# A selective scan whose B and C rows are partly broadcast by DMA, with part of the drive products on GpSimd

**Profiler page.** One profiled execution on the slowest core, in us unless ns is written; L12 is line 12 of the kernel. 1 busy time (PEld: TensorE's weight loads), 2 busy tenths in 40 slices (PEclk: granted clock), 3 DMA queues, 4 the chain that ended last, 5 costly groups with the idle time before them and its releaser, 6 DMA issues.

```text
span 1948.9 us, 25273 instructions
## 1 busy us (share of the span) xinstructions
PE 1449.9 (74%) x5768; PEld 772.1 (40%) x5768; DVE 1441.9 (74%) x2052; ACT 1040.0 (53%) x2097; POOL 810.5 (42%) x804
## 2 busy tenths in 40 slices
PE   8767667666667678666666666676759969999959
PEld 4433333333333334333333333333433328569732
DVE  1339999999999963499999999999445462831256
ACT  0656666666666645666666666666234433501124
POOL 0006667666667640266676666766400010000000
PEclk9989999999999999899999999999979986997779
DMA  6000000000000000000000000000100000001000
GB/s 253 1 0 1 1 1 1 1 2 1 1 1 1 0 1 0 1 1 1 1 1 1 2 1 1 1 2 1 46 1 1 1 0 1 1 1 40 1 1 24
DMA packets 3755, 19.16 MB, mean 10 GB/s; under 512 B 1369, under 2 KB 2393, under 8 KB 2649
## 3 DMA queue, kind: packets, MB, share of 16 engines
q1 hardware_dynamic: 3611, 17.60, 2.5%
HBM read 16.47 MB, written 1.13 MB: 9 GB/s over the span
## 4 chain that ended last, share of the span: by engine, by line
PE 34%; DVE 32%; issue 16%; ACT 9%; POOL 7%; DVEq 1%; POOLq 0%; DMA 0%; ACTq 0%
DVE big L1127 12%; DVE big L1153 10%; ACT psum L846 6%; POOL nb L289 5%; PE psum L355 5%; PE psum L661 3%; PE psum L405 2%; PE psum L466 2%; PE psum L481 2%; DVE big L1310 2%; PE psum L651 2%; PE psum L442 2%; PE psum L386 2%; PE psum L677 2%; PE psum L707 2%
## 5 line engine op out<-in xcount | busy, mean ns | idle before, releaser
L1153 DVE TENSOR_TENSOR_SCAN big<-psum,big 128x367 f32<-128x367 f32 x768 | 700.6, 944 | 5.0 <-ACT psum L846 3.4
L289 POOL TENSOR_TENSOR big<-big 128x367 f32<-128x367 f32 x384 | 390.7, 1020 | 416.2 <-DVE big L1153 397.3
L846 ACT ACTIVATE psum<-big,mw 128x367 f32<-128x367 f32 x776 | 440.6, 568 | 136.2 <-DVE big L1153 94.1
L289 POOL TENSOR_TENSOR nb<-big 128x367 f32<-128x367 f32 x384 | 363.2, 946 | 170.1 <-DVE big L1153 162.9
L386 PE MATMUL psum<-big,sel 128*128 128x367 bf16 x386 | 128.4, 333 | 338.0 <-DVE big L1127 332.3
L405 PE MATMUL psum<-nb,cst 128*128 128x367 f32 x768 | 279.0, 480 | 24.1 <-POOL nb L289 24.1
L405 PE MATMUL psum<-big,cst 128*128 128x367 f32 x768 | 283.0, 480 | 0.7
L853 ACT ACTIVATE big<-psum 128x367 f32<-128x367 f32 x386 | 183.3, 475 | 179.2 <-PE psum L393 104.1
L386 PEld LDWEIGHTS psum<-big,sel 128*128 128x128 bf16 x386 | 37.2, 96 | 527.7 <-DVE big L1127 517.3
L1127 DVE TENSOR_TENSOR big<-big,psum 128x734 f32<-128x734 f32 x192 | 172.2, 897 | 8.6 <-PE psum L386 6.1
L1127 DVE TENSOR_TENSOR big<-dtu,psum 128x734 f32<-128x734 f32 x192 | 172.2, 897 | 6.2 <-PE psum L386 5.8
(11 more groups left out here) (220 smaller groups left out, 2111.0 us busy)
## 6 DMA issues: line engine op xcount, KB each, us to landing
big<-in_x SPq DMA_DIRECT2D x4, 2176.0 KB, 18.5
mw<-in_mw SPq DMA_DIRECT2D x2, 852.0 KB, 17.9
big<-in_e SPq DMA_DIRECT2D x1, 1682.5 KB, 7.0
big<-in_e SPq DMA_DIRECT2D x1, 1364.0 KB, 6.6
out_h<-H SPq DMA_DIRECT2D x6, 183.5 KB, 1.9
big<-in_inp SPq DMA_DIRECT2D x1, 1024.0 KB, 16.5
big<-in_mphi SPq DMA_DIRECT2D x1, 768.0 KB, 10.6
big<-in_w SPq DMA_DIRECT2D x1, 289.1 KB
```

Source lines behind the costliest of these rows:

```text
L289: nc.gpsimd.tensor_tensor(prod[j % 4], HB[:, j, :], csb[n % 2], ALU.mult).then_inc(hc_done, 1)
L846: nc.scalar.activation(decay_bank(si, j), dt_[q][:, half * TC:(half + 1) * TC], ACT.Exp, scale=col(l, M_A + half * NS + n)).then_inc(da_re ...
L1153: nc.vector.tensor_tensor_scan(HB[:, j, :], decay_bank(si, j), dbu[n % 2][:, half * TC:(half + 1) * TC], 0.0 if first else HB[:, j, TC - 1 ...
```

**Old kernel.**

| what | value |
|---|---|
| median of three runs | 1957.78 us (1955.2 to 1958.08) |
| profiled execution | 1951.05 us, its span 1948.9 us |
| busy over the span | PE 74%, DVE 74%, ACT 53%, POOL 42% |
| 150 to 760 us (first layer's scan): busy | PE 424.94, DVE 566.98, ACT 384.10, POOL 390.31 us; TensorE clock 0.99 |
| 820 to 1440 us (second layer's scan): busy | PE 425.35, DVE 571.32, ACT 387.08, POOL 394.85 us; TensorE clock 0.99 |
| 1440 to 1949 us (all that follows): busy | PE 443.94, DVE 237.90, ACT 168.26, POOL 8.94 us; TensorE clock 0.85 |

**Computes.**

```python
ssm = einsum('btd,ed->bte', u, xproj_w)
dt_r, Bm, Cm = ssm[..., :R], ssm[..., R:R + N], ssm[..., R + N:]
dt = softplus(einsum('btr,dr->btd', dt_r, dtproj_w) + dtproj_b)
dA = exp(dt[..., None] * A)
dBu = (dt * u)[..., None] * Bm[:, :, None, :]
h = dA_t * h + dBu_t              # one step in t, for every d and n
y_t = einsum('bdn,bn->bd', h, C_t)
y = y + u * D_param
y = y * silu(gate)
```

**Modification.** The row C_n reaches all partitions by a DMA that reads one row of a small DRAM tensor 128 times, into a ring of six buffers; the chunk's 32 rows of B and C are stored there first. The seven even states from 2 to 14 get their row of B in the same way, and GpSimd forms dt*u*B for them. The other nine keep the matmul broadcast, now in fp32, with no residue to subtract, and VectorE's product. VectorE multiplies y by the gate straight from PSUM in two halves; there is no copy of y. One step of the softplus polynomial becomes a Square on ScalarE, the decays use four PSUM banks instead of three, the sums over n lag two states instead of one, and the loops over chunks are written out.

```diff
+VEC_DRIVEN = (0, 1, 3, 5, 7, 9, 11, 13, 15)
+POOL_DRIVEN = (2, 4, 6, 8, 10, 12, 14)
...
+        bc_rows = nc.dram_tensor("bc_rows", (3, 2 * NS, TC), fp32).ap()
...
+        def scan_sp(sp, l):
+            def save(S):
+                sp.wait_ge(pre_act, 3 * S + 1)
+                sp.dma_start(bc_rows[S % 3], ssm[S % 3][0:2 * NS, :]).then_inc(saved[S % 3], 16)
+            save(SLOTS * l)
+            for s in range(SLOTS):
+                S = SLOTS * l + s
+                sp.wait_ge(saved[S % 3], 16 * (S // 3 + 1))
+                for n in range(NS):
+                    if n in POOL_DRIVEN:
+                        g = NP * S + POOL_DRIVEN.index(n)
+                        if g >= 3:
+                            sp.wait_ge(pool_dbu, g - 2)
+                        sp.dma_start(bsb[g % 3], bc_rows[S % 3, n:n + 1, :].broadcast_to([128, TC])
+                                     ).then_inc(bload[g % 3], 16)
+                    g = NS * S + n
+                    if g >= 6:
+                        sp.wait_ge(hc_done, 2 * (g - 5))
+                    sp.dma_start(csb[g % 6], bc_rows[S % 3, NS + n:NS + n + 1, :]
+                                 .broadcast_to([128, TC])).then_inc(cload[g % 6], 16)
+                    if n == 8 and s + 1 < SLOTS:
+                        save(S + 1)
...
         def scan_pool(pool, l):
+            for s in range(SLOTS):
+                S = SLOTS * l + s
+                for n in range(NS):
+                    if n + 2 in POOL_DRIVEN:
+                        k = POOL_DRIVEN.index(n + 2)
+                        g = NP * S + k
+                        if k == 0:
+                            pool.wait_ge(pre_dve, PD * S + 4)
+                        pool.wait_ge(bload[g % 3], 16 * (g // 3 + 1))
+                        if g >= 2:
+                            S2, m = (S, n - 2) if k >= 2 else (S - 1, POOL_DRIVEN[k - 2])
+                            pool.wait_ge(scanned, 32 * S2 + 2 * m + 2)
+                        nc.gpsimd.tensor_tensor(
+                            dbup[g % 2].rearrange("p (h t) -> p h t", h=2),
+                            dtu[S % 2].rearrange("p (h t) -> p h t", h=2),
+                            bsb[g % 3].unsqueeze(1).broadcast_to([128, 2, TC]),
+                            ALU.mult).then_inc(pool_dbu, 1)
+                    g = NS * S + n
+                    pool.wait_ge(cload[g % 6], 16 * (g // 6 + 1))
+                    for half in range(2):
+                        j = 2 * n + half
+                        if 32 * S + j >= 4:
+                            pool.wait_ge(y_acc, 32 * S + j - 3)
+                        pool.wait_ge(scanned, 32 * S + j + 1)
+                        nc.gpsimd.tensor_tensor(prod[j % 4], HB[:, j, :], csb[g % 6],
                                                 ALU.mult).then_inc(hc_done, 1)
-                        if j == POOL_GATE_AT:
-                            pool.wait_ge(y_out, 2 * S + CR_YOUT)
-                            g = big1[:, ds((SLOTS + s) * UW, UW)]
-                            nc.gpsimd.tensor_tensor(g, g, y1, ALU.mult).then_inc(gated, 1)
...
+        def rep_b(pe, l, s, n):
+            S = SLOTS * l + s
+            g = NV * S + VEC_DRIVEN.index(n)
+            if g > 0:
+                pe.wait_ge(dbu_done, g)
+            if n == 0:
+                pe.wait_ge(pre_act, 3 * S + 1)
+            nc.tensor.matmul(bank(2), ident[:, n:n + 1].broadcast_to([128, 128]), ssm[S % 3],
+                             start=True, stop=True).then_inc(brep, 1)
...
-            if piece == 0:
-                nc.vector.tensor_tensor(res[lo], ssmf[lo], b[lo], ALU.subtract).then_inc(pre_dve, 1)
-            elif piece == 1:
-                nc.vector.tensor_tensor(res[hi], res[hi], b[hi], ALU.subtract).then_inc(pre_dve, 1)
-            elif piece == 2:
-                nc.vector.scalar_tensor_tensor(dt_[q], spl, -0.5 / LEAD ** 2, spl, ALU.add,
-                                               ALU.mult).then_inc(pre_dve, 1)
...
+        def gate_y(dve, S):
+            for half in range(2):
+                dve.wait_ge(y_acc, 32 * S + 31 + half)
+                at = (S % SLOTS) * UW + half * TC
+                g = SG[:, at:at + TC]
+                nc.vector.tensor_tensor(g, g, bank(half), ALU.mult).then_inc(gated, 1)
...
+                    if n in VEC_DRIVEN:
+                        g = NV * S + VEC_DRIVEN.index(n)
+                        dve.wait_ge(dbu_done, g + 1)
+                        driven = dbu[g % 2]
+                    else:
+                        g = NP * S + POOL_DRIVEN.index(n)
+                        dve.wait_ge(pool_dbu, g + 1)
+                        driven = dbup[g % 2]
+                    if 32 * S + j >= 32:
+                        dve.wait_ge(hc_done, 32 * S + j - 31)
                     nc.vector.tensor_tensor_scan(
+                        HB[:, j, :], decay_bank(j), driven[:, half * TC:(half + 1) * TC],
+                        0.0 if first else HB[:, j, TC - 1:TC], ALU.mult,
+                        ALU.add).then_inc(scanned, 1)
+                    if j == GATE_AT and s > 0:
+                        gate_y(dve, S - 1)
...
-        def copy_c(act, l, s, n):
-            act.wait_ge(crep, 193 * l + 16 * s + n + 1)
-            act.wait_ge(hc_done, 32 * (12 * l + s) + 2 * n - 2 + CR_HC)
-            nc.scalar.activation(csb[n % 2], bank(4), ACT.Identity).then_inc(ccopied, 1)
```

More of the change, by code:

```diff
@@ L41 @@
 SERIES_BELOW = 1.0 / 64
-PD = 7
+PD = 4
+VEC_DRIVEN = (0, 1, 3, 5, 7, 9, 11, 13, 15)
+POOL_DRIVEN = (2, 4, 6, 8, 10, 12, 14)
+NV, NP = len(VEC_DRIVEN), len(POOL_DRIVEN)
 SKIP_AT = 12
[L45 to L48, removed]
+GATE_AT = 4
+PE_PIECE_AT = (0, 3, 4)
+ACT_PIECE_AT = (3, 5, 6, 5, 6, 6, 7, 7, 8, 8, 9, 11, 11)
+DVE_PIECE_AT = (19, 24, 26, 28)
 V_PREG, V_PREB, V_POSTG, V_POSTB, V_NFW, V_G0, V_B0 = range(7)
@@ L95, in fusion_program @@
         prod = [scan_buffer(TC) for _ in range(2)]
-        ssmf = scan_buffer(TC)
-        bcs = [scan_buffer(184).bitcast(bf16)[:, 0:TC] for _ in range(2)]
+        ssm = [scan_buffer(TC) for _ in range(2)]
         dt_ = [scan_buffer(UW) for _ in range(2)]
@@ L102, in fusion_program @@
         hn2 = sb("hn2", [128, max(SLOTS * SW, BATCH * AW)])
+        dbup = [hn2[:, 1113 * i + 4:1113 * i + 4 + UW] for i in range(2)]
+        spare_rows = [hn2[:, at:at + TC] for at in (738, 1851, 2230, 2597, 2964, 3343, 3710, 4077)]
+        csb += spare_rows[0:4]
+        bsb, ssm = spare_rows[4:7], ssm + spare_rows[7:8]
         LG = hn2[:, 0:AW * BATCH].rearrange("p (q b w) -> p q b w", q=2, b=2)
@@ L230, in fusion_program @@
         outp_ready, z_updated = sem("outp_ready"), sem("z_updated")
[L231 to L234, removed]
+        pre_mm, pre_act, pre_dve = sem("pre_mm"), sem("pre_act"), sem("pre_dve")
+        brep, dbu_done, pool_dbu = sem("brep"), sem("dbu_done"), sem("pool_dbu")
+        saved = [sem(f"saved{i}") for i in range(3)]
+        cload = [sem(f"cload{i}") for i in range(6)]
+        bload = [sem(f"bload{i}") for i in range(3)]
+        da_ready, scanned, sp_sq = sem("da_ready"), sem("scanned"), sem("sp_sq")
+        hc_done, y_acc, gated = sem("hc_done"), sem("y_acc"), sem("gated")
         stored = sem("stored")
-        CR_SCAN, CR_DBU, CR_HC, CR_YACC, CR_CC, CR_YOUT = 4, 4, 4, 4, 2, 3
         SETUP = 16 * 5
         t["r_soft"], t["r_top"] = 20 + 3, (14, 20 + 19)
+        def scan_sp(sp, l):
[20 more added lines that the diff above has]
+                        save(S + 1)
         @block.sync
@@ L256, in _ @@
                 sp.dma_start(X[:, b, :], t["x"][:, b * XW:(b + 1) * XW]).then_inc(xload[b], 16)
+            for l in range(LAYERS):
+                scan_sp(sp, l)
             sp.wait_ge(z_updated, 15)
@@ L277, in scan_pool @@
         def scan_pool(pool, l):
[L279 to L289, removed]
-                                                ALU.mult).then_inc(hc_done, 1)
-                        if j == POOL_GATE_AT:
-                            pool.wait_ge(y_out, 2 * S + CR_YOUT)
-                            g = big1[:, ds((SLOTS + s) * UW, UW)]
-                            nc.gpsimd.tensor_tensor(g, g, y1, ALU.mult).then_inc(gated, 1)
@@ L396, in sum_state @@
         def sum_state(pe, l, s, n):
-            S = 12 * l + s
+            S = SLOTS * l + s
             for half in range(2):
                 j = 2 * n + half
-                pe.wait_ge(hc_done, 32 * S + j + 1 + CR_HC)
-                if n == 0:
-                    pe.wait_ge(y_out, 2 * S + half - 1 + CR_YOUT)
+                pe.wait_ge(hc_done, 32 * S + j + 1)
+                if n == 0 and S > 0:
+                    pe.wait_ge(gated, 2 * S + half - 1)
                 nc.tensor.matmul(bank(half), ident, prod[j % 4], start=(n == 0),
@@ L407, in sum_state @@
                 if n == SKIP_AT:
-                    nc.tensor.matmul(bank(half), diag[:, half, :],
-                                     U[:, ds(s * UW + half * TC, TC)], start=False, stop=False)
```

(179 more changed lines are left out.)

64 lines of the change are left out of this document (17 added, 47 removed).

**After the run.** About level: a run takes 0.23% more time than it did.

The changed kernel takes 1961.81 us (median of 20 runs, 1957.42 to 1966.77), the kernel before 1957.86 us in the same comparison; the ratio is 1.0023, with a 95% interval of 1.0012 to 1.0033. The profiled execution after has a span of 1964.3 us.

A forecast was written before the change was run, and what follows sets the result against it. VectorE was taken to bound the kernel at 47.5 us a chunk, the bound moving to GpSimd at 43.7 us with coupling; 24 x (47.5 - 43.7) = 91 us gained, 10 given back, hence 1,870 us, range 1,815 to 1,920.

The forecast's parts named there:

- the price of the moved work: Scan chunk: VectorE 47.5 - 8.2 + 1.1 = 40.4 us; GpSimd 31.4 us kept plus 11.3 us gained, 42.7 us.
- The 10 us taken off for the first broadcasts of the two layers: Start of each layer: broadcast loads hidden except some 5 us, so 10 us of the gain given back.
- each waits for the other's products within about two states, so I add 1 us: VectorE and GpSimd in each scan chunk: 1 us for mutual waits, making 43.7 us a chunk.
- The risk: Both engines disturb operand reads: GpSimd products 1.2 us, wide ones 2.0, chunk 52.4, kernel about 2,075 us; chance of slower 0.09.
- booked as a saving: VectorE, per chunk: the larger subtraction removed at 1.03 us, part of the 8.2 us taken off.
- a smaller risk: TensorE in the scan: too little work to keep its granted clock of 0.99, making sums late; no size given.
- ScalarE's relief: ScalarE: its copies of C go away, but it was not the bound; no gain counted.

**Why the forecast of a gain was wrong.**

**The outcome's main cause.** The change's gain was there and two new stalls ate it, each about as large as the other. First, VectorE's polynomial step for the next chunk, whose two inputs both lie in SBUF, was kept out while GpSimd ran product after product, and took 6.18 us (median) where its counterpart had taken 0.90 us. Second, TensorE's order at the end of a chunk put a matmul that waits for a late product ahead of the sums that free GpSimd's product buffers. With GpSimd made to pause for that step the kernel took 1880.28 us, with TensorE's order changed alone 1865.27 us, with both 1811.82 us (3 us below the low end of the forecast's range), against 1961.81 us as changed and 1957.86 us before.

**Right, a little high: the price of the moved work.** The forecast took 40.4 us a chunk for VectorE and 42.7 us for GpSimd, with GpSimd the new bound. With both stalls out a chunk takes 42.0 us, and of 300 us GpSimd is busy 287.70 and VectorE 291.82 (40.9 us a chunk), so the two are balanced. Priced as in the forecast, GpSimd's work comes to 41.3 us a chunk there: its products take 0.94 us on average where the forecast had 0.98, the wide ones 1.57 to 1.65 us where it had 1.61. VectorE's gate product from PSUM took 513 ns where 537 ns was forecast. The 10 us taken off for the first broadcasts of the two layers don't show: the first scan began at 141.60 us as changed, at 142.16 us before, and the gap between the two layers' scans fell from 99.8 to 95.1 us.

**Wrong: "each waits for the other's products within about two states, so I add 1 us".** That allowance for the coupling was the term that failed. As changed, a chunk held, on VectorE: the blocked step, 6.18 - 0.92 = 5.3 us; three other steps with both inputs in SBUF, 0.39 + 0.56 + 0.40 = 1.35 us (1.37, 1.45 and 1.29 us, against 0.98, 0.89 and 0.89 us before); and the wait for TensorE, 19.5 us in the 6.05 chunks of a 300 us stretch, 3.2 us. Together 9.9 us; 40.4 + 9.9 = 50.3 us, and the trace has 49.6 us.

**The risk was named, the wrong way round.** The forecast saw that the two engines might disturb each other's reads, and took it that GpSimd's products would slow to 1.2 and 2.0 us. On average they did not: as changed they took 0.93 us over the whole run, 0.98 us before. It was before that GpSimd stood more often: 120 of its 768 products took over 1.3 us, such as those that began some 0.16 us behind a VectorE step with both inputs in SBUF (1.43 to 1.66 us in place of 0.83); as changed 38 did. Now VectorE stood. And the rows had a sign that it can: a subtraction of half the partitions and 367 columns in the kernel before took 1.03 us on average where the least of its 26 took 0.54 us, though its columns are half those of steps that take 0.9 us. Both its inputs lie in SBUF. It was booked as a saving, and not read as a wait inside an instruction. Before, GpSimd's products had 93 us of pauses ahead of them in 300, nearly all for a scan, and no such step waited for long; filling these pauses is what the change does.

**That the inputs' place is what counts, was shown apart.** With Square written to PSUM, so that the same step reads one input there, and GpSimd's program untouched, the step took 0.896 us (median of 24) in the midst of GpSimd's products; then the next step with both inputs in SBUF, a predicated copy, was blocked instead, for 5.4 us, and the kernel took 1934.75 us. So the loss is not that one instruction's, and curing it at one place hands it on. The Trainium skill, in "SBUF — State Buffer", section "Who interferes with whom", says that a VectorE instruction with two SBUF inputs contends with a GpSimd instruction that reads SBUF, while one with at most one such input does not, outside the 2-port perf modes. The traces agree: 6.18 us with two, 0.896 us with one.

**The order on TensorE was not looked at.** The forecast's sum has no term for the boundary between two chunks. The replication for the next chunk's state 0 waited 4.90 us for VectorE's product for state 15, with the sums for state 12 behind it; GpSimd stood 4.61 us and VectorE 3.84 us. The clock has a part in it: in the 5.5 us after that pause the granted clock was 0.50, and 1.00 from 435.6 us on. A lower clock was named in the forecast as a smaller risk, without a price; it came, from 0.99 to 0.88 over the first layer's scans. Of the 97 us that the order alone gave back, some 24 us (an estimate) are the blocked step's, which took 0.93 to 1.66 us in five chunks of that variant; how much of the rest is the order and how much the clock, was not separated.

**Not the cause: the DMA broadcasts.** They moved 83 to 86 GB/s through the scans as changed, and 104 GB/s in the 1811.82 us variant, whose VectorE scans took 934 ns in their largest group, as before (942 ns). ScalarE's relief (384 to 284 us busy) was, as forecast, off the path: VectorE's scans waited 0.9 us for ScalarE in 300 us, before and after.

**What to carry to other kernels.**

Before work is moved to an engine that has pauses, look at what lives on these pauses: here a VectorE step with both inputs in SBUF that met a gapless run of GpSimd stood for some 5 us, and an allowance of 1 us for coupling became 9.9 us. Give all such steps one input in PSUM (one alone hands the wait on to the next), or make GpSimd wait for them at a place where GpSimd is ahead. In a program in order, put an instruction that waits for a late product behind those whose results are wanted now: one line moved on TensorE was worth 97 us.

**What the runs showed of the hardware that was not expected.**

- The block can outlast many GpSimd instructions. VectorE's step began 1.3 us into one GpSimd product and ended 0.77 us after the sixth in a row had ended, when GpSimd had nothing to run. With GpSimd held back for it, it took 1.27 us (median). A later step of the same chunk waited for one product only, and the product behind it, begun 0.50 us after the step, took 1.64 us in place of 0.83 to 0.98. The section of the Trainium skill named above says that issue order decides which of the two blocks; the later step agrees with that, but the first lost to five further products that began after it. What decides stays open.
- Such a wait shows as a long instruction, not as idle time: the 6.34 us record has no idle time ahead of it, and VectorE counts as busy through all of it. A slice of 9 tenths busy was no sign of work.
- After a pause of 4.90 us TensorE's granted clock was 0.50, its lower level of 1.2 GHz, for the next 5.5 us: two matmuls in 1.22 us instead of four in 1.23 us. Earlier in the same chunk, after a pause of 5.11 us behind the blocked step, it was 0.53 from 417.0 to 422.0 us. Over the first layer's scans the clock was 0.88 as changed, against 0.99 before and 0.99 from 300 to 600 us with both stalls out.
